# Moving a LayerNorm's normalisation from VectorE to ScalarE in a ViT block with routed experts

**Trace summary.** One profiled execution on the slowest core, in us unless ns is written; L12 is line 12 of the kernel. 1 busy time (PEld: TensorE's weight loads), 2 busy tenths in 40 slices (PEclk: granted clock), 3 DMA queues, 4 the chain that ended last, 5 costly groups with the idle time before them and its releaser, 6 DMA issues.

```text
span 481.3 us, 14569 instructions
## 1 busy us (share of the span) xinstructions
PE 438.2 (91%) x3878; PEld 389.1 (81%) x3879; DVE 293.5 (61%) x1018; ACT 313.4 (65%) x816; POOL 245.8 (51%) x290
## 2 busy tenths in 40 slices
PE   5888899999999776989999999999999999999990
PEld 4667676677767555878999999999999999999990
DVE  1545789888988964754555565555555555556560
ACT  1245887787788764536766676667766776667640
POOL 3223467777777667424324356653553445344553
PEclk9978999999999855799999999999999999999996
DMA  7963846757784133236233344544433434333323
GB/s 230 258 172 108 199 144 189 209 169 204 207 240 136 48 92 114 73 82 114 37 63 54 47 69 70 69 68 61 69 61 52 60 61 69 62 44 35 34 26 33
DMA packets 41722, 49.73 MB, mean 103 GB/s; under 512 B 6387, under 2 KB 32995, under 8 KB 41668
## 3 DMA queue, kind: packets, MB, share of 16 engines
q1 hardware_dynamic: 27028, 33.93, 26.9%
q0 software_dynamic: 14640, 15.16, 19.6%
HBM read 30.83 MB, written 18.23 MB: 102 GB/s over the span
## 4 chain that ended last, share of the span: by engine, by line
PE 73%; DVE 8%; issue 8%; POOL 4%; ACT 2%; DMA 2%; another core or an unknown queue 1%; POOLq 1%; DVEq 0%; ACTq 0%; SPq 0%
PE bank L566 24%; PE bank L600 15%; PE bank L576 13%; PE bank L473 6%; PE bank L551 3%; PE bank L479 2%; POOL routed_rows L1486 2%; PE bank L542 2%; PE bank L498 2%; PE bank L521 1%; ACT p_spread L821 1%; PE bank L499 1%; PE bank L514 1%; DMA wtok_sb<-w_tok 1%
## 5 line engine op out<-in xcount | busy, mean ns | idle before, releaser
L566 PE MATMUL bank<-rT,w_now 128*128 128x128 f32 x912 | 120.6, 282 | 2.0 <-ACT rT L821 2.0
L566 PEld LDWEIGHTS bank<-rT,w_now 128*128 128x128 f32 x912 | 111.3, 194 | 7.9 <-ACT rT L821 2.7
L859 ACT ACTIVATE k_spread<-bank,w_now 128x128 f32<-128x128 f32 x231 | 68.1, 372 | 57.4 <-PE bank L576 54.9
L1574 POOL DMA_INDIRECT out_rows<-x_sb,row_to x40 | 64.1, 1602 | 75.8 <-DVE x_sb L1263 34.2
L821 ACT ACTIVATE w_now<-w_sb 128x1158 f32 x77 | 89.9, 1170 | 12.7 <-issue 6.6
L1240 DVE TENSOR_TENSOR v_sb<-bank,w_now 128x384 f32<-128x384 f32 x77 | 42.9, 557 | 76.4 <-PE bank L576 56.0
L600 PE MATMUL bank<-w_sb,p_spread 128*128 x474 | 84.5, 327 | 0.6 <-DVE half_s L1263 0.3
L1486 POOL DMA_INDIRECT routed_rows<-packet,row_i x64 | 63.9, 999 | 31.4 <-issue 15.2
L600 PEld LDWEIGHTS bank<-w_sb,p_spread 128*128 128x128 f32 x474 | 76.0, 190 | 1.6 <-issue 1.4
L1253 DVE SCALAR_TENSOR_TENSOR p_spread<-k_spread,v_sb 128x384 f32<-128x384 f32 x79 | 44.2, 560 | 33.7 <-ACT k_spread L859 30.1
L576 PE MATMUL bank<-rT,w_now 64*128 64x128 f32 x912 | 63.0, 285 | 0.0
(11 more groups left out here) (239 smaller groups left out, 656.4 us busy)
## 6 DMA issues: line engine op xcount, KB each, us to landing
x_sb<-patches SPq DMA_DIRECT2D x16, 384.0 KB
w_sb<-w SPq DMA_DIRECT2D x32, 192.0 KB
w_sb<-w SPq DMA_DIRECT2D x16, 288.0 KB
w_sb<-w SPq DMA_DIRECT2D x64, 48.0 KB
wtok_sb<-routed_rows SPq DMA_DIRECT2D x25, 106.0 KB
out_rows<-h SPq DMA_DIRECT2D x16, 96.0 KB
routed_rows<-zero_row SPq DMA_DIRECT2D x13, 106.0 KB
x_sb<-routed_rows SPq DMA_DIRECT2D x10, 106.0 KB
```

Source lines behind the costliest of these rows:

```text
L566: last = mm(dst[:, c * P:(c + 1) * P], w[:, a:a + P], t[:, part, :], start=(start and c == 0), stop=(not start and c == ICH - 1))
L859: last = nc.scalar.activation(gate_act[b][:, a:a + P], ps_glu[b][:, a:a + P], ACT.Silu, bias=weights_of(j, buf)[:, GLU_B + c:GLU_B + c + 1 ...
L1574: G.indirect_dma_start(out=out, out_offset=bass.IndirectOffsetOnAxis(ap=row_to[:, b % NY:b % NY + 1].bitcast(U32), axis=0), in_=y_out[b % ...
```

**Starting point.**

| | before |
|---|---|
| median of 3 runs | 479.02 us (479.0 to 481.18) |
| profiled execution, own time | 483.28 us |
| span of the profile | 481.3 us |
| PE busy | 438.2 us (91%) |
| DVE busy | 293.5 us (61%) |
| ACT busy | 313.4 us (65%) |
| POOL busy | 245.8 us (51%) |

**Computes.**

```python
def _layernorm(x, axis=-1, eps=1e-05):
    m = jnp.mean(x, axis=axis, keepdims=True)
    v = jnp.var(x, axis=axis, keepdims=True)
    return (x - m) / jnp.sqrt(v + eps)

h = tok(x, W, b)                       # 2048 tokens of 192 numbers: patches of 768 @ W + b
h = h + attn(_layernorm(h), ...)       # 128 sequences of 16 tokens, 12 heads of 16, rotary embedding, causal
h = h + ffn(_layernorm(h), ...)        # rmsnorm, 16 experts, 4 per token by top-k, inner size 384
```

**Change tried.** VectorE's operation `xn = (h0 - mean) * rstd` goes. GpSimd makes one more number per row behind `rstd`, `shift1 = rstd * mean * -1`, and ScalarE makes `xn = rstd * h0 + shift1` as the last operation of its step. VectorE's `bn_aggr`, which writes the mean and variance that GpSimd now reads later, waits for the `xn` of the tile before.

```diff
+        shift1 = sb("shift1", [P, 1])
...
 # ScalarE, last in its step
+                if tile(0) is not None:
+                    t = tile(0)
+                    act.wait_ge(s["rstd1_ready"], t + 1)
+                    act.wait_ge(s["shift1_ready"], t + 1)
+                    wait(act, s["xn_turned"], t)
+                    nc.scalar.activation(xn[:], h0[:, t, :], ACT.Identity, bias=shift1[:], scale=rstd1[:]
+                                         ).then_inc(s["xn_ready"], 1)
...
 # VectorE
             def embed_aggr(t):
+                wait(dve, s["xn_ready"], t)
                 dve.wait_ge(s["stats1_ready"], t + 1)
                 alone(dve)
                 V.bn_aggr(mv1[:], stats1[:]).then_inc(s["mv1_ready"], 1)
-
-            def norm(t):
-                dve.wait_ge(s["rstd1_ready"], t + 1)
-                wait(dve, s["xn_turned"], t)
-                V.tensor_scalar(xn[:], h0_of(t), mv1[:, 0:1], rstd1[:], ALU.subtract, ALU.mult
-                                ).then_inc(s["xn_ready"], 1)
...
                 at(2, score_max)
                 if n != TILES + 2:
                     at(4, norm2)
-                at(0, norm)
                 at(2, score_minus_max)
...
 # GpSimd, embed_root
                 G.tensor_tensor(rstd1[:], ve1[:], power2[:, 0:1], ALU.pow).then_inc(s["rstd1_ready"], 1)
+                pool.wait_ge(s["rstd1_ready"], t + 1)
+                G.tensor_scalar(shift1[:], rstd1[:], mv1[:, 0:1], -1.0, ALU.mult, ALU.mult).then_inc(s["shift1_ready"], 1)
```

More of the change, by code:

```diff
@@ L268, in build @@
         setup_pool, setup_dve, setup_act = sem("setup_pool"), sem("setup_dve"), sem("setup_act")
-        names = ("embedded h0_ready stats1_ready mv1_ready ve1_ready rstd1_ready xn_ready xn_turned xnT_ready "
+        names = ("embedded h0_ready stats1_ready mv1_ready ve1_ready rstd1_ready shift1_ready xn_ready xn_turned xnT_ready "
                  "qk_done v_done rope_c_ready rope_s_ready qk_ready v_ready q_turned k_turned qT_ready k_spread_ready scores_done "
```

**Effect.** Slower: a run takes 1.5% more time than it did.

| | before | after |
|---|---|---|
| median of 10 runs each, same chip | 479.38 us (477.05 to 482.23) | 486.6 us (484.46 to 491.09) |
| ratio, 95% interval | | 1.015 (1.0106 to 1.0193) |
| profiled execution, own time | 483.28 us | 490.09 us |
| span of the profile | 481.3 us | 488.3 us |

What follows compares the result with a forecast made beforehand. The prediction took the time at which xn is ready to set the ten full steps; ten losses of 0.18 us on the mean gave 1.8 us, none given back in the experts' phase, so 480.8 us, range 478.2 to 483.2.

Steps and rivals of the forecast that it cites:

- the bias operation: On POOL between rstd and xn: one added operation, 0.26 us by its like, with about 0.08 us for its own wait.
- what bounds the steps: In the ten full steps, the time at which xn is ready sets the step, not VectorE's load; TensorE waits 0.43 us.
- The freed time: On VectorE, 0.37 us removed per tile, mostly given away as more idle time ahead of the rotary product.
- the rival: VectorE's order holds the ten full steps, 0.3 us comes off each: 476 us; chance of faster by over 0.5%: 0.15.
- the loss per step: In the ten full steps: 0.42 us where POOL comes last, 0.06 us where VectorE does, 0.18 us on the mean.
- the averaging: Over ten full steps: 0.18 us mean loss, as steps alternate and the loop through POOL spans two of them.
- nothing in the filling: In the six filling steps TensorE didn't wait for xn, so no loss was counted there.
- POOL's order of work as a second cost: On POOL, 0.34 us more ahead of its scatters, in an order of work nearly as long as a step.
- The ScalarE pass itself: On ScalarE, between rstd and xn: a pass of 0.55 us in place of VectorE's 0.37.

**Why the prediction was wrong.**

**Main cause.** The change lengthens the path from POOL's `rstd` (the reciprocal root of the first norm) to TensorE's transposes of the normed tile `xn`, and that path lies in the loop that sets the length of the ten full steps of the tile pipeline. In the step on which the loop passes it took 0.67 us before and 1.31 us after, and a pair of full steps grew by as much, from 18.86 to 19.50 us, and to 19.55 in a second profile. That is 0.33 us a step on the mean and 3.3 us over ten, counted in steps at the full clock. Taking the change apart shows it. With the pass alone on ScalarE, without the bias operation, the path is 0.87 us and the kernel 0.5% slower. With the pass left on VectorE and the bias from POOL waited for, it is 0.98 us and 0.8% slower. With both it is 1.31 us and 1.1 to 1.5% slower. With the bias made by POOL but not used for `xn`, it is 0.65 us and the time is unchanged (ratio 1.0012, interval 0.9973 to 1.0052). The rest of the pair, without the path, is 18.19 to 18.32 us in all of these.

**What the path does not explain.** The 3.3 us are less than the measured loss of 7.2 us (479.38 to 486.6), or of 4.2 us in the second comparison of the same two kernels (481.48 to 485.66). Each timed execution has its mean granted clock on record. In the second comparison this was 0.956 on the mean for the kernel before and 0.952 for the changed one, and a straight line fitted through the executions that the ratios rest on, of all five kernels, gives an estimate of 2.2 us per 0.01 of clock. At equal clock the changed kernel is then 4.0 us slower than before (standard error 0.8), the one with the bias waited for 2.8 (0.6), the one with the pass alone on ScalarE 0.8 (0.6) and the one with the bias unused -0.3 (0.6). The growth of the pairs gives 3.3, 2.2, 1.2 and 0.0 us. So in this comparison the path and the clock account for the loss within its noise. Why the first comparison gave 3 us more than the second stays open; the intervals of their ratios (1.0106 to 1.0193 and 1.0045 to 1.0175) overlap.

**Right in part: what bounds the steps.** The prediction said that the time at which `xn` is ready sets the step, and that VectorE's load doesn't. VectorE, relieved of 0.37 us per tile, had 0.86 to 1.18 us of idle time ahead of its rotary product in the full steps at the full clock, in place of 0.59. The freed time became idle time, as was said, and the rival, in which VectorE's order of work holds the steps and the kernel gains, did not come true. But VectorE's order was close to the limit before: `xn` started 0.27 us behind the start of the VectorE operation ahead of it in the one step and 0.26 in the other, in which `rstd` had been there for 0.51 us. Without `xn` in that order the shorter step of each pair went down to 9.15 us, from 9.26. The direction was forecast, at 1.8 us, but with a chance of 0.38 for a loss of over 0.5%.

**Wrong: the loss per step.** The forecast was a loss of 0.18 us a step, 1.8 us in all; the path cost 0.33 us a step, 3.3 us in all. Two terms were mis-sized. The first is the bias operation: priced at 0.26 us by the second norm's like, it took 0.44 us in four of the five long steps, those that hold the loop, and 0.59 in the fifth. There it runs beside VectorE's subtraction of the row maximum (113.11 to 113.46, the bias 113.08 to 113.52); in the short steps it took 0.27 us. VectorE gets to that subtraction earlier because `xn` is gone from ahead of it (0.13 us behind the end of `rstd` in place of 0.44), so part of the time freed came back as a slower POOL. The Trainium skill, "SBUF — State Buffer", section "Who interferes with whom", states that a VectorE instruction with two SBUF inputs contends with a GpSimd instruction that reads SBUF. The overlap in the trace agrees: the subtraction has two such inputs, and beside VectorE's row maximum, with one, the same operation took 0.27 us. No run took this apart by itself, so this share of 0.17 us is argued and not shown. The second term is the averaging: the loss was taken as 0.42 us in one kind of step and 0.06 in the other, and then 0.18 on the mean, less than the 0.24 that these two give, with no row for it. In the trace the loop passes through the path once in two steps and each time in full, so all 0.64 us counts per pair. With the path's cost put right, and nothing else, the forecast would have been 482.3 us, still inside the range of 478.2 to 483.2.

**Missing: an eleventh wait.** The prediction counted TensorE's ten waits for `xn` in the full steps and nothing in the filling. Between the two, ahead of the transposes of tile 5, TensorE stood idle for 1.32 us before, until 0.15 us behind the end of `xn`, and for 1.95 us after: 0.6 us more.

**Wrong: POOL's order of work as a second cost.** The prediction held it to be nearly as long as a step. POOL was busy for 7.2 of 9.5 us, the means of nine full steps. With the bias made and unused, the pair of steps stayed at 18.87 us against 18.86. POOL had room.

**Missing: the clock.** The sum priced only waits, and put the clock at nothing without a reason. In the two profiles of the changed kernel the granted clock fell to the lower level, 1.2 GHz, within the full steps, twice and once, and each fall made a step 1.3 to 1.45 us longer. In the profile before, it didn't fall there. Of the ten full steps' 4.8 us of growth in the second profile of the changed kernel, 1.45 us is this and 3.3 us the path; of 6.0 us in the first, 2.75 and 3.3. What is left between the 482.3 us of a right path and the measured 486.6, beyond the upper end of 483.2, is the clock's share, the eleventh wait and the open part named above. The kernel before had falls of its own in the filling of its profile, so the falls in single profiles say little of the timed difference. That the added waits bring the falls on is not shown. The six profiles hint at it at one place: TensorE's wait just ahead of tile 5 was 1.95, 1.96 and 1.67 us in the three that fell behind it, and 1.58, 1.32 and 1.25 us in the three that didn't. Elsewhere a fall was seen with the bias unused, where the path was as before.

**The ScalarE pass itself** was priced right, 0.55 us against VectorE's 0.37. The Trainium skill, "ScalarE: Activation LUTs", section "Rules for kernel authors", advises to budget about 0.3 us for an ACTIVATE with a bias per row and 0.83 ns per element, an estimate of 0.46 us for 192 elements; the trace has 0.55, with a scale per row as well. The same section recommends VectorE for additions and multiplications; on this path that holds, by 0.18 us a pass.

**What to carry to other kernels.**

Before work is moved off an engine, ask whether that engine's load or the latency of one result holds the step. Here VectorE, the engine relieved, already waited 0.59 us in each step, and `xn`, the result that TensorE waited for, got one more operation and a slower pass on its way. Count a latency per turn of the loop that it lies in, not per step. To test a two-part change, make the four combinations: a part that runs but that nobody waits for tells load from latency.

**What the runs showed of the hardware.**

- The same POOL operation on 128x1 numbers took 0.27 us beside a VectorE operation with one input of 128x192 and 0.44 us beside one with two such inputs, which began 0.03 us behind it and ended 0.06 us ahead of it. That the second input is the cause is argued from these overlaps.
- Just before the transposes of tile 5, TensorE worked 0.34 of 2.3 us in one profile of the changed kernel and 0.37 in the other, and 0.65 with the bias waited for and the pass on VectorE. Behind each of these the granted clock fell from 1.00 to its lower level, for 3.3 to 3.6 us. With the pass alone on ScalarE it worked 0.72 of the 2.3 us, in the kernel before 0.90, with the bias unused 0.91, and the clock stayed at 1.00. In later steps a wait of 1.25 us was followed by a fall once and in most steps by none.
- One stall on VectorE, with no releaser in the trace, was 6.5 us in one profile of the changed kernel and 2.3 us in another of the same kernel, as in the kernel before: the first pair of profiles alone would have charged 4.2 us of it to the change.
